# Eight gathers over 112 to 127 partitions, and 42 single-row transfers from SyncE, in a graph-layer kernel

## The chip, the cores and the metric

The kernel runs on one core of one Trainium2 chip. The metric is the device time of one execution in microseconds (us). A core has five engines that take their instructions from queues of their own: TensorE (PE; its weight loads are shown as PEld), VectorE (DVE), ScalarE (ACT), GpSimd (POOL) and SyncE (SP). They meet through semaphores. SP, ACT and POOL also issue the DMAs; a row with a "q" behind the engine's name (SPq, ACTq) is an instruction of that engine's queue that does no arithmetic: a register load, a DMA issue.

## The reference: what is computed

One layer of a graph network with 6250 nodes (96 features) and 100000 edges, sorted by their target:

```python
h = relu(layernorm(x))
node_feat = mlp(h, W_node, ...)                 # relu(h @ W + b), then normalised over all rows
edge_feat = mlp(edge_attr, W_edge, ...)         # 4 attributes -> 96, the same
message   = concat([h[row], h[col], edge_feat]) # row = source node, col = target node of an edge
message   = mlp(message, W_msg, ...)
agg       = segment_sum(message, col)
out       = x + agg + node_feat
```

Each edge needs the row of its source node. The sources are in no order, so 100000 rows of 384 bytes have to be fetched by index.

## The kernel before, in words

The edges are cut into 196 groups of four tiles of 128 edges. The kernel runs through these stages:

- **Set-up** (to about 85 us): the node rows are normalised, multiplied by the first part of the message weights and stored in HBM as `p_table`; the edge attributes are split and stored as `x_stack`. Then `q_table`, the same for the target nodes, is made.
- **Statistics pass** (`p1`, about 82 to 263 us): 98 units of two groups. For each unit SP loads a slice of `x_stack` into one of four buffers `xs` (L524), PE multiplies it (L918), ACT applies the relu (L761) and DVE gathers the statistics of the edge features (L1182). A loop is four units; loops 0 to 6 are written out first, then loops 7 to 23 (P1_LOOPS is 24), each with a call of `load_p1` (L548), then two units at the end.
- **Main pass** (about 283 to 971 us): 196 groups. For each, PE makes the edge part and the target part (L978), DVE adds the source rows (`add_gathered`, L1279), ACT applies the relu, PE sums the messages into a window of target nodes (L989), DVE adds the window to the result. SP issues four loads of `q_table` for each group (L596).
- **Tail** (971 us to the end): the message normalisation and the output.

Source rows come in four ways. Groups 0 to 11 (RAW is 12) are gathered from the input before `p_table` exists. POOL gathers nearly all others from `p_table`: `gather` (L635) issues one indirect DMA for each tile of 128 edges (`row_gather`, L641), each filling 128 partitions of one slot of the tile `ring`. The tile has room for 60 groups, fewer in the second half, and before POOL fills a slot again it waits until DVE has added the group that was in it (L666). After each group POOL waits until the gather of three groups earlier has landed (AHEAD is 3) and then counts up `gathered` (L670, L671), for which DVE waits (L1277). Groups 186 to 189 (NEAR) are made by matmuls (L1001), with their operands made by DVE (L1332). Groups 190 and 191 (FAR) are fetched one row at a time by ACT and SP into the tile `far`.

SP's share of these single rows is `load_far` (L532): for each partition it loads eight row numbers from `src_idx` into registers with one instruction (`far_indices`, L413), then issues one DMA of one row for each (L538). In loops 7 to 23 of the statistics pass it does nine such rows after each `load_p1` (L549 to L551), 153 in all; the rest come in the main pass. The order of each engine's work is fixed by the program; nothing is scheduled at run time.

The change touches `gather` and `row_gather` of POOL, the loops 7 to 23 of SP, and `add_gathered` of DVE.

Of the kernel before, what the change touches and what calls it, by code (L numbers as in the profile page):

```python
# [17 lines left out]
N, E, C, EF = 6250, 100000, 96, 4  # L18
P = 128
TILE = P  # L20
TPG = 4
# [27 lines left out]
RAW = 12  # L49
# [24 lines left out]
P1_PEELED = Q_LOOPS + RAW_LOOPS  # L74
# [16 lines left out]
HOT_BUFS = 4  # L91
NEAR_AT, NEAR_GAP = 106, 5
HOT_TURNS = (2, 2, 2, 1, 0)


W_GATHER, W_SCALES, W_DIAG = (8, 4), 9, 2
# [2 lines left out]
def graph_layer(nc, x_rows, x_nodes, x_t, src_cols, src_near, dst_cols, dst_rows, row_bases, tile_bases, edge_rows, packed, w_edge,  # L99
# [4 lines left out]
    p_table = nc.dram_tensor("p_table", (NP, C), fp32, kind="Internal").ap()  # L104
# [3 lines left out]
    with ExitStack() as ctx:  # L108
        def sb(name, shape, dt=fp32):
            return ctx.enter_context(nc.sbuf_tensor(name, shape, dt))  # L110

        def sem(name):
            return ctx.enter_context(nc.semaphore(name))


        ring = sb("ring", [P, RING * TPG * C])
# [26 lines left out]
        src_idx = sb("src_idx", [P, NTILES], i32)  # L143
# [108 lines left out]

        gather_done = [sem(f"gather_done{k}") for k in range(4)]
        gathered = sem("gathered")
        far_in = [sem(f"far_in{k}") for k in range(len(FAR))]
        stage_in = [sem(f"stage_in{c}") for c in range(PARTS)]
        cols_in = sem("cols_in")
# [52 lines left out]
        def at(i, j):  # L310

            return i + j // BODY, j % BODY
# [8 lines left out]
        def wait(eng, s, value):  # L321

            if not isinstance(value, int) or value > 0:
                eng.wait_ge(s, value)

        def tiles(i, j):
            return LAST_TILES if isinstance(i, int) and num(i, j) == NG - 1 else TPG
# [21 lines left out]
        def far_before(g):  # L349

            return sum(f <= g for f in NEAR + FAR)

        def slot(g):

            return g if g < RING else g - RING if g < RING + MID else (g - RING - MID) % LATE

        def slot_freed(g):

            return g + 1 - (RING if g < RING + MID else MID if g < RING + MID + LATE else LATE)

        def pool_groups():

            return [g for g in range(RAW, NG) if g not in NEAR + FAR]
# [19 lines left out]
        def near_turns(g):  # L383

            tile, turn = divmod(g - NEAR_AT, NEAR_GAP)
            if not 0 <= tile < NEAR_T:
                return []
            first = tile * HOTS + sum(HOT_TURNS[:turn])
            return list(range(first, first + HOT_TURNS[turn]))

# [27 lines left out]
        def p1_quads(i, k):  # L418

            if not isinstance(i, int) or i >= Q_LOOPS:  # L420
                return []
            u = 4 * i + k
            return [q for q in (u, u + 1) if q < NQ and (q == u or u == 4 * Q_LOOPS - 1)]
# [16 lines left out]
        def quad(q):  # L440

            return min(4, NB - 4 * q) if q < NQ else TPG

        def rows_of(q):

            return zn[:, 4 * q:4 * q + quad(q), :] if q < NQ else raw[:, (q - NQ) * TPG:(q - NQ + 1) * TPG, :]
# [42 lines left out]
        def _(sp):  # L489
# [29 lines left out]
            def load_p1(i, units=4):  # L519
                for k in range(units):  # L520
                    u = i * 4 + k

                    wait(sp, p1_lin, u - 3)
                    sp.dma_start(xs[0:KROWS, k, :], x_stack[0:KROWS, bass.ts(u, 2 * GROUP)]).then_inc(p1_x[k], 16)  # L524
                if isinstance(i, int) and 0 < i <= Q_LOOPS:

                    for q in [q for j in range(4) for q in p1_quads(i - 1, j)]:
                        sp.wait_ge(q_kept, q + 1)
                        sp.dma_start(q_table[512 * q:512 * q + 128 * quad(q), :].rearrange("(b p) c -> p b c", p=P),
                                     rows_of(q)).then_inc(q_stored, 16)  # L530

            def load_far(n):  # L532

                nonlocal far_nodes
                p, t = FAR_BY_ACT + n // FAR_T, n % FAR_T
                if t == 0:
                    far_nodes = far_indices(mybir.EngineType.SP, p)
                sp.dma_start(far[p:p + 1, t * C:(t + 1) * C], p_table[bass.ds(far_nodes[t], 1), :]).then_inc(  # L538
                    far_in[t // TPG], 16)

            far_nodes = None
            for i in range(P1_PEELED + 1):
                load_p1(i)
# [2 lines left out]
            sp.wait_ge(z_ready, N_LN + N_RAW)  # L546
            for i in range(P1_PEELED + 1, P1_LOOPS):
                load_p1(i)  # L548
                for n in range(FAR_P1):  # L549
                    if n // 9 == i - P1_PEELED - 1:  # L550
                        load_far(n)  # L551
# [23 lines left out]
            with sp.If(outside < 1):  # L575
# [9 lines left out]
                for g in range(NG):  # L585
                    i, j = at(0, g)
                    if g % 2 == 0:
                        load_edges(g // 2 + 2)
                        _, at_node = nc.values_load_multi_w_load_instructions(  # L589
                            bases[0:1, NG + g * TPG:NG + (g + 2) * TPG], [mybir.EngineType.SP], min_val=0,  # L590
                            max_val=N - 1,
                            skip_runtime_bounds_check_because="a node of an edge, below N by the kind of input")
# [7 lines left out]
                    for c in part_step(g, -2):  # L600
                        sp.wait_ge(pre_added, RING)
                        wait(sp, low_made, c + 1 - STAGES)
                        rows = p_table[c * PART_B * P:min((c + 1) * PART_B, NN) * P, :]
# [29 lines left out]
        @block.gpsimd  # L633
        def _(pool):
            def gather(g, table, done):  # L635

                for t in range(tiles(0, g)):
                    tile = g * TPG + t
                    row_gather(slot(g) * TPG + t, table, src_idx[:, tile:tile + 1], done)

            def row_gather(tile, table, idx, done):  # L641
                nc.gpsimd.indirect_dma_start(  # L642
                    out=ring[:, tile * C:(tile + 1) * C], out_offset=None, in_=table,
                    in_offset=bass.IndirectOffsetOnAxis(ap=idx, axis=0)).then_inc(done, 16)

            pool.wait_ge(src_first, 16)
            for g in range(RAW):
                gather(g, x_rows, raw_done[g // RAW_CHUNK])

            pool.sem_inc(gathered, RAW)  # L650
            pool.wait_ge(src_in, 16)
            pool.wait_ge(p_stored, 16 * NQ)
            pool.wait_ge(flag_ready, 1)
            outside = pool.value_load(flag[0:1, 0:1], min_val=0, max_val=2 * P)
            with pool.If(outside < 1):
                by_pool = pool_groups()
                for n in range(len(by_pool) + AHEAD):
                    if n < len(by_pool):
                        g = by_pool[n]
                        if g == node_slot:  # L660

                            pool.wait_ge(q_stored, 16 * NQ)
                        if g == splits_slot:

                            pool.wait_ge(stack_stored, 16 * len(STACK))
                        wait(pool, pre_added, slot_freed(g))  # L666
                        gather(g, p_table, gather_done[n % 4])
                    m = n - AHEAD
                    if m >= 0:
                        pool.wait_ge(gather_done[m % 4], 64 * (m // 4) + 16 * tiles(0, by_pool[m]))  # L670
                        pool.sem_inc(gathered, 1)  # L671
            with pool.Else():
                pool.wait_ge(q_stored, 16 * NQ)

                pool.wait_ge(p_kept, NQ + RAW)
                with pool.Fori(0, NG) as g:
                    pool.wait_ge(gen_turn, g + 1)
                    pool.wait_ge(gen_dst, g * 32 + 32)
                    pool.sem_inc(gen_claimed, 1)
                    for t in range(TPG):  # L680
                        row_gather(t, p_table, src_idx[:, t:t + 1], gen_rows)
                        row_gather(TPG + t, q_table, gen_i[:, t:t + 1], gen_rows)
# [377 lines left out]
        def _(dve):  # L1060
# [187 lines left out]
            with dve.If(outside < 1):  # L1248
# [14 lines left out]
                def add_gathered(i, j):  # L1263

                    i, j = at(i, j)
                    if not exists(i, j):
                        return
                    g, n = num(i, j), tiles(i, j) * C
                    dve.wait_ge(pre_summed, g + 1)
                    if g in NEAR:  # L1270
                        dve.wait_ge(near_made, (g - NEAR[0] + 1) * TPG)
                        rows = near[:, (g - NEAR[0]) * (TPG * C):(g - NEAR[0] + 1) * (TPG * C)]
                    elif g in FAR:
                        dve.wait_ge(far_in[g - FAR[0]], 16 * P * TPG)
                        rows = far[:, (g - FAR[0]) * (TPG * C):(g - FAR[0] + 1) * (TPG * C)]
                    else:
                        dve.wait_ge(gathered, g + 1 - far_before(g))  # L1277
                        rows = ring[:, slot(g) * (TPG * C):slot(g) * (TPG * C) + n]
                    V.tensor_tensor(pc[:, j % 2, 0:n], pc[:, j % 2, 0:n], rows, ALU.add).then_inc(pre_added, 1)  # L1279

# [190 lines left out]
```

## Time and profile before

| What | Value |
|---|---|
| Device time, median of 2 runs | 986.18 us (985.56 to 986.81) |
| Profiled execution, first to last instruction (its span; no other time of it is listed) | 989.9 us |
| PE busy | 773.9 us (78%) |
| DVE busy | 662.5 us (67%) |
| ACT busy | 380.2 us (38%) |
| POOL busy | 717.1 us (72%) |
| Mean granted TensorE clock | 0.910 of full speed |

The page of the profile gives busy times, the DMA queues, the chain of work that ended last, and groups of instructions. Times in the trace count from the first instruction. Register loads and DMA issues of a queue are not counted as busy, so SP has no busy time at all, and what it does is read from its timeline and from the chain.

### The profile page before, as it was taken

To read this page: it belongs to the slowest core of one execution; us is meant where nothing else is said; L and a number is where in the kernel's file an instruction comes from. 1 tells how busy PE (TensorE), PEld (TensorE's weight loads), DVE (VectorE), ACT (ScalarE), POOL (GpSimd) and SP (SyncE) were. 2 spreads that over 40 slices of the span, in tenths; PEclk is the share of its full clock that TensorE was granted. 3 is DMA by queue.
4 is the path that set the end of the run, shared out by engine and by line. 5 is a ranking of instruction groups with operands and counts; after the bars stand their busy time and mean duration, and the time that the engine had idled before them with its cause. 6 is when DMAs were issued, how large, how long until landed. Compare 5 with 4: busy or idle time off the path is not lost.

```text
span 989.9 us, 21860 instructions
## 1 busy us (share of the span) xinstructions
PE 773.9 (78%) x4750; PEld 622.5 (63%) x4822; DVE 662.5 (67%) x1590; ACT 380.2 (38%) x648; POOL 717.1 (72%) x762
## 2 busy tenths in 40 slices
PE   1744695666438888888878888989999899899998
PEld 1714472222138777777777777777777778777784
DVE  7667868788835555555577775666767766766665
ACT  2743597666413333333344443222222222222230
POOL 6777777777777777777777777777777777777730
PEclk9856798556559999999999999999999999999999
DMA  9476523333543333333444433333333323332313
GB/s 294 119 269 179 132 72 75 81 80 80 131 104 74 72 73 73 76 73 72 91 102 92 100 72 83 66 64 77 64 66 75 67 64 76 64 66 64 67 42 98
DMA packets 102661, 91.31 MB, mean 92 GB/s; under 512 B 73637, under 2 KB 78389, under 8 KB 102408
## 3 DMA queue, kind: packets, MB, share of 16 engines
q1 hardware_dynamic: 76144, 51.04, 19.6%
q0 software_dynamic: 24256, 37.31, 17.6%
q10 hardware_dynamic: 2136, 1.62, 0.6%
q8 instruction: 39, 0.64, 0.3%
q14 instruction: 86, 0.70, 0.3%
HBM read 72.00 MB, written 14.54 MB: 87 GB/s over the span
## 4 chain that ended last, share of the span: by engine, by line
SPq 29%; PE 29%; issue 13%; DVE 11%; ACTq 7%; ACT 5%; DMA 4%; DVEq 1%
SPq L596 15%; PE pd L989 9%; PE pb L1001 7%; ACTq L823 5%; PE pc L978 4%; DVE ring L1332 4%; SPq L538 4%; SPq L589 4%; PE pc L876 3%; SPq L524 2%; ACTq L413 2%; SPq L580 2%; DMA big_a<-zeros 2%; PE pa L918 1%; DMA xs<-x_stack 1%
## 5 line engine op out<-in xcount | busy, mean ns | idle before, releaser
L642 POOL DMA_INDIRECT ring<-p_table,src_idx x710 | 671.2, 945 | 216.5 <-issue 194.9
L989 PE MATMUL pd<-hm 128*97 128x193 f32 x1564 | 292.8, 329 | 0.0
L978 PEld LDWEIGHTS pc<-w3q,r_sb 128*128 128x128 f32 x1564 | 201.4, 194 | 101.8 <-issue 50.2
L978 PE MATMUL pc<-w3q,r_sb 128*128 128x96 f32 x1564 | 210.1, 278 | 64.5 <-issue 30.7
L989 PEld LDWEIGHTS pd<-hm 128*97 128x97 f32 x1564 | 246.0, 166 | 3.4
L799 ACT ACTIVATE r_sb<-pa 128x512 f32<-128x512 f32 x196 | 116.7, 596 | 274.2 <-issue 173.3
L1285 DVE TENSOR_TENSOR gram<-gram,pd 97x97 f32<-97x97 f32 x196 | 50.2, 256 | 174.6 <-PE pd L989 166.6
L809 ACT ACTIVATE hm<-pc 128x384 f32<-128x384 f32 x196 | 96.1, 490 | 181.6 <-DVE pc L1279 173.2
L1182 DVE BATCH_NORM_STATS2 edge_st<-r_sb 96x512 f32 (+1 forms) x196 | 121.5, 675 | 35.6 <-ACT r_sb L761 34.2
L1279 DVE TENSOR_TENSOR pc<-pc,ring 128x384 f32<-128x384 f32 x194 | 108.4, 559 | 43.2 <-PE pc L978 42.8
L1001 PE MATMUL pb<-ring 128*128 128x288 bf16 x784 | 112.4, 287 | 21.7 <-DVE ring L1332 21.7
L1258 DVE TENSOR_TENSOR hm<-hot_n,pb 128x384 f32<-128x384 f32 x196 | 107.8, 550 | 29.2 <-issue 26.4
L1332 DVE TENSOR_TENSOR ring<-ring,pb 128x896 bf16<-128x896 f32 x112 | 117.0, 1080 | 0.5 <-issue 0.2
L1001 PEld LDWEIGHTS pb<-ring 128*128 128x128 bf16 x784 | 69.0, 98 | 55.0 <-DVE ring L1332 40.0
L918 PE MATMUL pa<-xs,we_stack 128*97 128x512 bf16 x98 | 43.2, 535 | 54.4 <-DMA xs<-x_stack 44.9
L761 ACT ACTIVATE r_sb<-pa 96x1024 f32<-96x1024 f32 x49 | 50.0, 1021 | 41.8 <-PE pa L918 28.6
L918 PEld LDWEIGHTS pa<-xs,we_stack 128*97 128x97 bf16 x98 | 11.4, 158 | 80.2 <-ACT r_sb L761 48.2
L642 POOL DMA_INDIRECT ring<-in_x_rows,src_idx x48 | 45.7, 952 | 18.0 <-issue 14.0
L964 PE MATMUL pa<-xs,we_stack 128*128 128x512 bf16 x126 | 48.4, 384 | 10.8 <-DMA xs<-x_stack 10.8
L761 ACT ACTIVATE r_sb<-pb 96x1024 f32<-96x1024 f32 x49 | 49.9, 1019 | 5.9 <-DVE edge_st L1182 5.5
L1290 DVE TENSOR_TENSOR big_a<-big_a,pd 97x96 f32 x196 | 48.7, 248 | 0.0
L918 PE MATMUL pb<-xs,we_stack 128*97 128x512 bf16 x98 | 42.9, 532 | 3.6 <-ACT r_sb L761 3.5
(125 smaller groups left out, 477.9 us busy)
## 6 DMA issues: line engine op xcount, KB each, us to landing
w3q<-q_table SPq DMA_DIRECT2D x782, 11.2 KB
ring<-p_table,src_idx POOLq DMA_INDIRECT x710
ln_buf<-p_table ACTq DMA_DIRECT2D x704, 0.4 KB
xs<-x_stack SPq DMA_DIRECT2D x98, 72.0 KB
x_stack<-ring SPq DMA_DIRECT2D x6, 980.0 KB, 5.6
xs<-x_stack SPq DMA_DIRECT2D x98, 60.0 KB
ln_buf<-p_table SPq DMA_DIRECT2D x320, 0.4 KB
ring<-in_x_nodes SPq DMA_DIRECT2D x5, 480.0 KB, 10.8
```

What stands on the lines that cost most here:

```text
L596: sp.dma_start(w3q[M1:M1 + TWIN, j, t, :], q_table[bass.ds(at_node[g % 2 * TPG + t], TWIN), :]).then_inc(q_in[j], 16)
L642: nc.gpsimd.indirect_dma_start(out=ring[:, tile * C:(tile + 1) * C], out_offset=None, in_=table, in_offset=bass.IndirectOffsetOnAxis(ap=id ...
L761: nc.scalar.activation(r_sb[0:C, k % 2, :], (pa, pb)[k % 2][0:C, :, :].rearrange("c a b -> c (a b)"), ACT.Relu).then_inc(p1_relu, 1)
L799: nc.scalar.activation(r_sb[:, j % 2, 0:n], pa[:, j % 2, 0:n], ACT.Relu).then_inc(edge_relu, 1)
L918: last = nc.tensor.matmul((pa, pb)[k % 2][0:M1, half, :], we_stack[:, 0:M1], xs[:, k, half * GROUP:(half + 1) * GROUP], start=True, stop=True)
L978: last = nc.tensor.matmul(pc[:, j % 2, t * C:(t + 1) * C], r_sb[:, j % 2, t * TILE:(t + 1) * TILE], w3q[:, j, t, :], start=True, stop=True)
L989: last = nc.tensor.matmul(pd[0:M1, j % 2, 0:HW], hm[:, j, t, WIN:HW], hm[:, j, t, :], start=(t == 0), stop=(t == n - 1))
L1001: last = nc.tensor.matmul(pb[:, 1, 0:3 * C], hot_at(n)[:, b, :], parts[:, block, :, :].rearrange("p s c -> p (s c)"), start=(block == 0), ...
L1182: last = V.bn_stats(edge_st[:, bass.ds(u * 2 + half, 1), :].rearrange("c a s -> c (a s)"), r_sb[0:C, k % 2, half * GROUP:half * GROUP + n])
L1258: V.tensor_tensor(hm[:, j, 0:n, 0:WIN], dst_at[:, g * TPG:g * TPG + n].unsqueeze(2).to_broadcast([P, n, WIN]), window_ramp.unsqueeze(1).to ...
L1279: V.tensor_tensor(pc[:, j % 2, 0:n], pc[:, j % 2, 0:n], rows, ALU.add).then_inc(pre_added, 1)
L1332: V.tensor_tensor(hot_at(n), near_f[:, tile // TPG % 2, tile % TPG * TILE:(tile % TPG + 1) * TILE] .unsqueeze(1).to_broadcast([P, HOT_B, T ...
```

## The change

The eight tiles of groups 12 and 13 (tiles 48 to 55), the first that POOL gathers from `p_table`, are gathered over 127, 126, 125, 124, 120, 112, 121 and 127 partitions in place of 128. The 42 rows that this leaves out are fetched by SP, each by a register load of one row number and a DMA of one row into the same place of `ring`: three in each of the loops 7 to 20 of the statistics pass, between `load_p1` and the nine rows of `load_far`. DVE waits for all 42 before it adds group 12.

```diff
+PART_ROWS = {RAW * TPG + t: rows for t, rows in enumerate((127, 126, 125, 124, 120, 112, 121, 127))}
+REST = [(tile, p) for tile, rows in PART_ROWS.items() for p in range(rows, P)]
...
+        rest_in = sem("rest_in")
...
+            def load_rest(tile, p):
+                g, t = divmod(tile, TPG)
+                at_row = slot(g) * TPG + t
+                _, at_node = nc.values_load_multi_w_load_instructions(
+                    src_idx[p:p + 1, tile:tile + 1], [mybir.EngineType.SP], min_val=0, max_val=N,
+                    skip_runtime_bounds_check_because="a node of an edge, below N by the kind of input")
+                sp.dma_start(ring[p:p + 1, at_row * C:(at_row + 1) * C], p_table[bass.ds(at_node[0], 1), :]).then_inc(
+                    rest_in, 16)
...
             for i in range(P1_PEELED + 1, P1_LOOPS):
                 load_p1(i)
+                for tile, p in REST[(i - P1_PEELED - 1) * 3:(i - P1_PEELED) * 3]:
+                    load_rest(tile, p)
                 for n in range(FAR_P1):
...
-                    row_gather(slot(g) * TPG + t, table, src_idx[:, tile:tile + 1], done)
+                    rows = PART_ROWS.get(tile, P)
+                    row_gather(slot(g) * TPG + t, table, src_idx[0:rows, tile:tile + 1], done, rows)
 
-            def row_gather(tile, table, idx, done):
+            def row_gather(tile, table, idx, done, rows=P):
                 nc.gpsimd.indirect_dma_start(
-                    out=ring[:, tile * C:(tile + 1) * C], out_offset=None, in_=table,
+                    out=ring[0:rows, tile * C:(tile + 1) * C], out_offset=None, in_=table,
...
                         dve.wait_ge(gathered, g + 1 - far_before(g))
+                        if g == RAW:
+                            dve.wait_ge(rest_in, 16 * len(REST))
```

## Rows read from the trace of the kernel before

**Rows 1.** The page: chain by engine, the costliest group, the gathers' DMA queue.
```profile
SPq 29%; PE 29%; issue 13%; DVE 11%; ACTq 7%; ACT 5%; DMA 4%; DVEq 1%
L642 POOL DMA_INDIRECT ring<-p_table,src_idx x710 | 671.2, 945 | 216.5 <-issue 194.9
...
q0 software_dynamic: 24256, 37.31, 17.6%
```
**Rows 2.** Chain that ended last, by line: 149 to 260, 285 to 560, 610 to 968 us.
```profile
by line: SPq L538 31.8%; issue 16.9%; SPq L524 16.6%; SPq L413 11.5%; DMA xs<-x_stack 9.1%; PE pa L918 7.9%; ACT r_sb L761 3.7%; PE pb L918 3.3%; ACTq L324 0.1%
...
by line: SPq L596 53.4%; issue 18.9%; SPq L589 12.7%; SPq L580 6.3%; SPq L567 3.2%; SPq L604 1.2%; DMA res<-in_x_t 0.9%; PE pc L978 0.6%; ACTq L823 0.5%; PE pd L989 0.5%; ACT r_sb L799 0.4%; DVE pc L1279 0.3%; DVE pb L1311 0.2%; DVE pb L130
...
by line: PE pb L1001 20.2%; PE pd L989 20.0%; ACTq L823 12.6%; issue 11.8%; DVE ring L1332 11.5%; PE pc L978 7.3%; ACTq L413 5.0%; ACT r_sb L799 2.4%; DVEq L1341 1.9%; DVE pc L1279 1.8%; DVE hm L1258 1.8%; DVE big_a L1290 1.2%; DVE gram L12
```
**Rows 3.** SP's timeline, 149 to 260 us: start us, us, instructions merged.
```profile
149.92 4.46 SPq L538 DMA_DIRECT2D ln_buf<-p_table  x9
154.43 1.67 SPq L524 DMA_DIRECT2D xs<-x_stack  x4
156.28 4.39 SPq L538 DMA_DIRECT2D ln_buf<-p_table  x9
...
168.90 4.75 SPq L538 DMA_DIRECT2D ln_buf<-p_table  x9
...
258.74 0.78 SPq L524 DMA_DIRECT2D xs<-x_stack  x2
```
**Rows 4.** SP's lines L538 and L413, 149 to 260 us: count, ns min/median/max.
```profile
L538 SPq DMA_DIRECT2D ln_buf<-p_table x153: 224/228/283, 149.9 to 258.4; - x153
...
L413 SPq TENSOR_LOAD <-src_idx x20: 775/796/846, 148.9 to 257.5; - x20
```
**Rows 5.** Waits, 149 to 260 us, of SP and of PE: us in total, times, longest.
```profile
SPq L524 <- PE pb L918: 0.3, 1, 0.3
...
PE pa L918 <- DMA xs<-x_stack: 26.8, 15, 2.5
```
**Rows 6.** Register loads of one value (SP, DVE) and of eight (ACT): ns min/median/max.
```profile
L574 SPq TENSOR_LOAD <-flag x1: 454/454/454, 281.8 to 281.8; - x1
...
L1341 DVEq TENSOR_LOAD <-bases x196: 299/304/324, 290.9 to 970.5; - x196
...
L413 ACTq TENSOR_LOAD <-src_idx x88: 570/826/939, 293.6 to 945.0; - x88
```
**Rows 7.** The chain in order of time, from the statistics pass to the main pass.
```profile
258.74 2.19 DMA xs<-x_stack
260.97 1.11 PE pa L918 x2
...
266.44 5.33 DVE sc L1198
...
279.85 1.77 DVE w3q L1224
...
282.70 0.37 SPq L580
```
**Rows 8.** POOL's timeline: first and last gather of groups 12 and 13, first of 60.
```profile
64.49 0.94 POOL L642 DMA_INDIRECT ring<-p_table,src_idx  x1 [0.30 <-issue]
...
73.23 0.94 POOL L642 DMA_INDIRECT ring<-p_table,src_idx  x1 [0.30 <-issue]
...
304.84 0.94 POOL L642 DMA_INDIRECT ring<-p_table,src_idx  x1 [0.30 <-issue]
```
**Rows 9.** DVE's timeline: L1279 adds groups 0, 12 and 185.
```profile
290.93 0.57 DVE L1279 TENSOR_TENSOR pc<-pc,ring 128x384 f32<-128x384 f32 x1 [7.87 <-PE pc L978]
...
324.52 0.57 DVE L1279 TENSOR_TENSOR pc<-pc,ring 128x384 f32<-128x384 f32 x1 [1.61 <-PE pc L978]
...
942.11 0.56 DVE L1279 TENSOR_TENSOR pc<-pc,ring 128x384 f32<-128x384 f32 x1
```
**Rows 10.** POOL's last gather of group 185, and the gathers' times to landing.
```profile
933.49 0.94 POOL L642 DMA_INDIRECT ring<-p_table,src_idx  x1 [0.31 <-issue]
...
DMA to landing us min/median/max: 2.4/3.7/11.2
```
**Rows 11.** The chain in order of time: the last store of `x_stack` parts, the first load.
```profile
74.32 3.93 DMA x_stack<-ring
...
81.56 3.94 DMA xs<-x_stack
```

## The prediction

> **What bounds the kernel now.** The page comes first, and it misleads in one place: the costliest group by busy time is the gather on POOL, 710 times 0.945 us [rows 1], and since POOL issues one every 1.25 us from start to end, it looks like the bound. The chain that ended last says otherwise: of its 989.9 us, SP's queue and PE hold 29% each, and POOL does not appear [rows 1]. So I asked the chain stage by stage. In the loops of the statistics pass it lies on SP: single rows L538 32%, loads of `xs` L524 17%, register loads L413 12%. From 285 to 560 us it is SP again, with the loads of `q_table`. From 610 us it is mostly PE, with ACT's and DVE's work between [rows 2].
>
> The stage that matters is the first, because the change puts its new transfers there. SP's timeline shows a strict alternation, nine single rows in 4.39 to 4.75 us, then four loads of `xs` in 1.67 us, with a period of 156.28 - 149.92 = 6.36 us, seventeen times, from 149.92 to 258.74 us [rows 3]. Is SP full there, or does it wait? The waits answer it: in 111 us SP's queue waited for another engine once, for 0.3 us, while PE stood 26.8 us waiting for `xs` [rows 5]. So SP sets the pace of the loops and everybody else has room. What SP does more in a loop makes the loop longer by as much.
>
> **The change part by part.**
>
> *The 42 single-row transfers on SP.* Each is one register load of one row number, then the address arithmetic and the DMA issue. The second part is in the trace: a run of nine rows takes 4.39 us [rows 3] and holds one register load of 0.796 us [rows 4]. Less that load, 0.03 us of gap behind it and the last issue's 0.23 us, eight steps remain in 3.33 us: 0.42 us a row. The issue alone is 0.228 us [rows 4]; the rest is address arithmetic and the gaps.
>
> The load of a single value from `src_idx` is nowhere in the trace, so it is bounded. Below: DVE's one-value load, 0.304 us. Above: SP's own load of eight values, 0.796 us [rows 4]. Between them SP's only one-value load took 0.454 us, but behind a wait and not behind a DMA issue, while ACT's loads of eight values, which stand in different surroundings, spread from 0.570 to 0.939 us [rows 6]. The nearest row is SP's own 0.454 us; as these loads stand behind DMA issues I add 0.1 us and take 0.55 us. So one row costs 0.55 + 0.03 + 0.42 = 1.00 us, and 42 rows 42.0 us; with the two ends it is 42 x 0.754 = 31.7 us and 42 x 1.25 = 52.5 us. The Trainium skill has a harder floor: the page "DMA: Bandwidth & Descriptors", section "Latency and other measured facts", puts the floor of a register load from memory at about 600 ns. Rows 6 break it as a floor, so the measurement decides; by it the 42 rows would be 42 x 1.05 = 44.1 us, an estimate.
>
> Some runs of nine are longer, 4.75 us in place of 4.39 [rows 3]: four of the seventeen, 0.36 us each, a gap that comes back at regular distances in SP's program. The program grows by 168 instructions (four for each row) on 545 (153 x 3 + 66 + 20), so about one more, 0.4 us. Together 42.4 us, three rows (3.0 us) in each of fourteen loops, which go from 6.36 us to about 9.4.
>
> *Is any of it covered?* Not in the loops, as SP has no idle time to put it in. Behind them the chain goes on without slack: the last load of `xs` at 258.74 us, its matmul, the statistics on DVE (L1198, 5.33 us), the scales, and at 282.70 us SP starts the main pass [rows 7]. Nothing there is due at a fixed time. In the main pass the work of SP, ACT, PE and DVE is tied to the group's number, so it slides as a whole. Only POOL keeps a clock of its own. It is ahead: it gathers group 12 at 64.49 us [rows 8], and DVE adds it at 324.52 [rows 9]. At 304.84 us it reuses the slot of group 0 for group 60 [rows 8], which DVE frees at 291.5 [rows 9]; with the main pass 42.4 us later POOL will stand there for about 29 us, a new wait that costs nothing. Behind POOL's wait are its own next gathers alone, and the margin at the far end grows: the last tile of group 185 is issued by 934.4 us and lands 2.4 to 3.7 us later [rows 10], 4 us or more ahead of its use at 942.11 [rows 9]. POOL gives up 29 us and its consumer 42. So none of the 42.4 us comes back.
>
> *The eight smaller gathers.* 42 rows of 128 x 8 fewer. At the very most POOL's 0.945 us fall in proportion, 42 / 128 x 0.945 = 0.3 us in all, and POOL is not on the chain: nothing. They may also take longer, with no row to tell; POOL's wait at group 60 covers that up to 29 us.
>
> *Their transfers beside the last store.* The gathers of groups 12 and 13 are issued from 64.49 to 74.2 us [rows 8], and the chain runs through the last store of `x_stack` at 74.32 us (3.93 us) [rows 11]. A gather now takes 17.6% x 16 x 989.9 us / 758 = 3.7 us of engine time [rows 1], shared by 16 DMA engines. If the last gather's share all queued on one of them, the store's part there would end up to 3.7 us later. Without a row that shows it I take 0 and keep 3.7 for the upper end. Here the Trainium skill has a rule that speaks against the change: the page "DMA: Bandwidth & Descriptors", section "Why a DMA increments its semaphore by 16 and not by 1", splits a transfer over the largest k up to 16 that divides its slowest dimension, so 127 partitions sit on one engine. No row shows such a transfer; by the rule the sum would be up to 3.7 us more.
>
> *The wait for the 42 rows on DVE* stands ahead of the add of group 12. The last of the rows is issued in loop 20, three loops before the pass ends, and group 12 comes over 60 us after that pass [rows 7, 9]. It costs nothing.
>
> **The sum.** 42.4 us. On the profiled execution, 989.9 + 42.4 = 1032.3 us; that execution stands 3.7 us over the median of the two runs shown, so against the median 986.2 + 42.4 = 1028.6, say 1029 us.
>
> **The rivals.**
>
> *Not slower: the rows hide in the statistics pass.* That is so if the loop's pace comes from the ACT and DVE steps behind PE, with the four buffers of `xs` as cover for SP. It decides from the point where SP has 3 us spare in a loop of 6.36. The time would be 986 us. For it speaks only that four buffers are there; against it PE's 26.8 us of waiting for `xs` and SP's 0.3 us [rows 5]: the buffers are empty, not full. Chance 0.04. If even the register loads were free, 42 x 0.42 = 17.6 us would be left, which is within 2%.
>
> *POOL becomes the bound.* If a gather over an odd number of partitions were much slower to issue, POOL would be late for the whole main pass. It must first lose the 29 us that it would stand at group 60, and then the 4 us and 13 us of margin that remain to it, some 46 us over eight gathers: 5.8 us each, six times the present 0.94. At 10 us more for each it would be 80 - 46 = 34 us on top, 1063 us. Nothing in the profile speaks for it but that no such gather is there. Chance 0.02.
>
> *The change does not do what it says.* The counts add up (1 + 2 + 3 + 4 + 8 + 16 + 7 + 1 = 42), and all fall in loops 7 to 20. Chance 0.01, about the present time.
>
> **How the numbers follow.** The forecast, SP's extra work in full, has 0.93. Its bounds are 31.7 us and 52.5 + 0.4 + 3.7 = 56.6 us, thus 1018 to 1043 us; a little wider, 1017 to 1044, holds 0.85 or so. A measurement of this kernel can tell about 2% (20 us) from no change. All of the forecast lies beyond that, so slower has 0.93 + 0.02 = 0.95; of the other 0.05, 0.04 goes to within 2% and 0.01 to faster.
>
> **What would show it.** In the changed profile, SP's timeline should show three transfers into `ring` between the loads of `xs` and the nine rows, each about 1.0 us after the last, loops of 9.4 us, and the first load of the main pass (282.7 now) at about 325 us. The one-value register load would show its price at once. POOL should have one long wait for DVE at group 60, and the time from the start of the main pass to the end should stay as it is, 707 us. The prediction is wrong if SP's loops stay near 6.4 us, if POOL appears on the chain, or if the main pass gets shorter.

## The result and the profile after

The changed kernel takes 1030.33 us (1029.96 and 1030.70), the kernel before 986.18 us: a ratio of 1.0446, with a 95% interval of 1.0415 to 1.0476. It is 44 us slower; 1029 us was forecast. The profiled execution took 1029.96 us and has a span of 1028.1 us.

The page of the changed kernel: chain by engine, then the costliest group (its line is now L659).

```profile
PE 30%; SPq 29%; issue 14%; DVE 11%; ACTq 8%; ACT 5%; DMA 3%; DVEq 1%
...
L659 POOL DMA_INDIRECT ring<-p_table,src_idx x710 | 674.6, 950 | 240.4 <-issue 180.9
```

The shares look like those of before [rows 1], though the kernel is 44 us longer: a chain in percent does not show where time was added. The idle time ahead of the gathers does, 240.4 us in place of 216.5: POOL now stands somewhere. SP's timeline in the loops, start us and length us, to be held against [rows 3]:

```profile
157.41 1.67 SPq L529 DMA_DIRECT2D xs<-x_stack  x4
159.84 2.25 SPq L552 DMA_DIRECT2D ring<-p_table  x3
162.28 4.40 SPq L543 DMA_DIRECT2D ln_buf<-p_table  x9
166.73 1.68 SPq L529 DMA_DIRECT2D xs<-x_stack  x4
```

Three transfers into `ring` have come between, and a loop takes 166.73 - 157.41 = 9.32 us in place of 6.36. The 1.67 us for `xs` and the 4.40 us for nine rows are what they were. Lines L549 and L552 of the changed kernel, in ns min/median/max, give the price of one row:

```profile
L549 SPq TENSOR_LOAD <-src_idx x42: 501/516/569, 148.9 to 275.3; - x42
...
L552 SPq DMA_DIRECT2D ring<-p_table x42: 262/278/283, 149.6 to 276.0; - x42
```

The register load of one value from `src_idx`, which no row before showed, takes 0.516 us (the median of 42). POOL's timeline in the changed kernel has the eight gathers, one row each, and the first ordinary one behind them:

```profile
63.81 2.56 POOL L659 DMA_INDIRECT ring<-p_table,src_idx  x1 [0.30 <-issue]
66.68 0.99 POOL L659 DMA_INDIRECT ring<-p_table,src_idx  x1 [0.30 <-issue]
67.97 1.20 POOL L659 DMA_INDIRECT ring<-p_table,src_idx  x1 [0.30 <-issue]
69.47 1.29 POOL L659 DMA_INDIRECT ring<-p_table,src_idx  x1 [0.30 <-issue]
71.07 0.98 POOL L659 DMA_INDIRECT ring<-p_table,src_idx  x1 [0.31 <-issue]
72.36 0.96 POOL L659 DMA_INDIRECT ring<-p_table,src_idx  x1 [0.30 <-issue]
73.62 1.01 POOL L659 DMA_INDIRECT ring<-p_table,src_idx  x1 [0.30 <-DMA ring<-p_table,src_idx]
74.94 2.58 POOL L659 DMA_INDIRECT ring<-p_table,src_idx  x1 [0.30 <-issue]
77.82 0.95 POOL L659 DMA_INDIRECT ring<-p_table,src_idx  x1 [0.30 <-issue]
```

None is shorter than the ordinary 0.945 us [rows 1], and the two over 127 partitions take 2.6 us. Together they cost POOL 4 us more. What POOL waited for in the changed kernel (us in total, times, longest):

```profile
POOL ring L659 <- DVE pc L1298: 27.7, 13, 24.1
```

The longest, 24.1 us, is the new wait at group 60 until DVE has freed the slot of group 0; before, that gather went through at 304.84 us without one [rows 8]; now it is issued at 331.39 us.

The loops are also where nearly all the time went. Since the profile of before is of a long execution, I compare with a second profile of the kernel before (span 985.6 us, below). From the first load of `xs` in loop 7 to the last of the pass it is 113.3 us before and 155.5 us after, 42.2 us more; the rest of the span differs by 0.3 us in all.

### The profile page after: what moved, and what is told of

Read it like the earlier page. It is cut to its first block, busy times and chain, and to the rows that moved or that the text cites. A ratio compares the mean times of both kernels' runs of the same rounds, so it can differ in the third digit from the quotient of the medians.

```text
span 1028.1 us, 22028 instructions
## 1 busy us (share of the span) xinstructions
PE 777.0 (76%) x4750; PEld 624.9 (61%) x4822; DVE 662.7 (64%) x1590; ACT 379.7 (37%) x648; POOL 720.3 (70%) x762
## 4 chain that ended last, share of the span: by engine, by line
PE 30%; SPq 29%; issue 14%; DVE 11%; ACTq 8%; ACT 5%; DMA 3%; DVEq 1%
SPq L612 11%; PE pd L1006 11%; PE pb L1018 7%; PE pc L995 6%; ACTq L840 5%; SPq L543 4%; DVE ring L1351 4%; SPq L605 3%; PE pc L893 3%; SPq L529 2%; SPq L549 2%; ACTq L418 2%; DMA big_a<-zeros 2%; SPq L418 2%; SPq L596 2%
## 5 line engine op out<-in xcount | busy, mean ns | idle before, releaser
L659 POOL DMA_INDIRECT ring<-p_table,src_idx x710 | 674.6, 950 | 240.4 <-issue 180.9
L935 PE MATMUL pa<-xs,we_stack 128*97 128x512 bf16 x98 | 46.0, 566 | 96.6 <-DMA xs<-x_stack 88.6
L935 PEld LDWEIGHTS pa<-xs,we_stack 128*97 128x97 bf16 x98 | 11.8, 164 | 123.2 <-issue 91.7
L659 POOL DMA_INDIRECT ring<-in_x_rows,src_idx x48 | 45.5, 948 | 17.5 <-issue 14.3
## 6 DMA issues: line engine op xcount, KB each, us to landing
w3q<-q_table SPq DMA_DIRECT2D x782, 11.2 KB
```

The lines of the kernel that those rows point to most:

```text
L659: nc.gpsimd.indirect_dma_start(out=ring[0:rows, tile * C:(tile + 1) * C], out_offset=None, in_=table, in_offset=bass.IndirectOffsetOnAxis( ...
L935: last = nc.tensor.matmul((pa, pb)[k % 2][0:M1, half, :], we_stack[:, 0:M1], xs[:, k, half * GROUP:(half + 1) * GROUP], start=True, stop=True)
```

## The experiments

My theory after the result: SP's issue time for the 42 rows is the loss, and the gathers add little. The rivals: the uneven gathers carry a part of the 44 us, through POOL or through their transfers; or a single-row transfer has a price of its own, whatever SP does for it.

**The single rows alone.**

```diff
-                    rows = PART_ROWS.get(tile, P)
+                    rows = P
...
-                sp.dma_start(ring[p:p + 1, at_row * C:(at_row + 1) * C], p_table[bass.ds(at_node[0], 1), :]).then_inc(
+                sp.dma_start(spare[n:n + 1, :], p_table[bass.ds(at_node[0], 1), :]).then_inc(
```

> Half of the change: SP makes all 42 single-row loads in loops 7 to 20, but into a spare tile that nobody reads, and POOL gathers 128 partitions as before. Theory (SP's issue time alone lengthens the statistics pass): the 42 rows cost 42 x 1.0 us again, so the time is that of the changed kernel, 1030 us within 3, with loops of 9.3 us. Rival (the smaller gathers, or the wait for the rows, cost part of it): 986 us, or clearly under 1025.

Measured: 1026.84 us (1025.5 to 1028.0), ratio 1.0409 (1.0378 to 1.0441). The loops take the same 155.5 us as in the changed kernel, from the first load of loop 7 to the last of the pass. So SP's rows alone account for about 40 of the 44 us. The value is a little under what was expected (1027 to 1033), and 3 to 4 us are left for the gathers.

**The uneven gathers alone**, and **all eight over 127 partitions**.

```diff
-                for tile, p in REST[(i - P1_PEELED - 1) * 3:(i - P1_PEELED) * 3]:
-                    load_rest(tile, p)
...
+            sp.dma_start(ring[112:P, RAW * TPG * C:(RAW + 2) * TPG * C],
+                         x_rows[0:128, :].rearrange("(p t) c -> p (t c)", t=8)).then_inc(rest_in, 16)
```

> The other half: the eight gathers over 112 to 127 partitions, without any single-row load; the places of the 42 rows are filled by one plain transfer of other rows ahead of the gathers, so the sums of 42 edges differ. Theory: the gathers add about 4 us to POOL's time, which stays inside the margin of about 4 to 6 us at group 185, so 986 us within 3. Rival (the gathers cost a part of the 44 us): over 992 us. It also says, with five rounds, where the kernel before stands.

> As the run with the gathers alone, but all eight over 127 partitions (eight rows filled by a plain transfer). In the changed kernel such a gather held POOL for 2.56 and 2.58 us in place of 0.94, so POOL would be 8 x 1.63 = 13 us later all along. Theory (POOL has a margin of some 4 to 6 us at group 185 when nothing delays the main pass): POOL comes onto the chain at the last groups and the time is 986 + 13 - 5 = 992 to 996 us. Rival (POOL's margin is larger, it never gets onto the chain): 986 us within 2. Rival (the 2.6 us were a disturbance and not the 127): 986 us, and gathers of 0.94 us.

Measured: 992.86 us, ratio 1.0064 (1.0039 to 1.0089), and 998.14 us, ratio 1.0120 (1.0093 to 1.0146). Both are above what the theory gave: the gathers are not free when the rows of SP are gone, and with eight of 2.54 us the kernel loses 11.4 us. The step that failed is POOL's margin, which I had put at 4 to 6 us. A profile of a second execution of the kernel before shows why.

> The kernel before once more, for a profile of an execution nearer its median; the one shown has a span of 989.9 us, about 5 us over that of the others. If the changed kernel lost 44 us by the times but only 38 us between the two profiles because of that one execution, this profile has a span near 985 us, the same loops of 6.36 us in the statistics pass, and POOL's margin at group 185 is about 1 us in place of 6. Rival (the profiles are alike, and the 6 us come from outside the span): about 990 us again.

Its span is 985.6 us, as the first case said. POOL's last gather of group 185 and DVE's add of that group in this execution:

```profile
935.48 0.94 POOL L642 DMA_INDIRECT ring<-p_table,src_idx  x1 [0.30 <-issue]
...
938.09 0.57 DVE L1279 TENSOR_TENSOR pc<-pc,ring 128x384 f32<-128x384 f32 x1 [1.08 <-issue]
```

The add comes 1.67 us after the last gather is issued (936.42 us), where it was 7.7 us in the execution that I had predicted from [rows 9, 10]. POOL's signal for group 185 comes 1.5 us after the issue. So POOL has no margin in this execution, whose time of 987.39 us lies close to the median: the kernel before ends POOL and the main pass within about 1 us of each other. One more execution is all that shows it directly; the two runs above agree with it. In the execution profiled first the main pass reached group 185 some 4 us later (942.11 for 938.09 us) and POOL issued its last gather 2 us earlier (933.49 for 935.48 us), and that alone gave POOL its 6 us.

**The gathers at a later place.** As the gathers alone, but for groups 20 and 21 (`PART_ROWS = {(RAW + 8) * TPG + t: ...`).

> As the run with the gathers alone, but the eight gathers over 112 to 127 partitions are those of groups 20 and 21, some 40 us after the last store of x_stack (42 rows filled by a plain transfer, so the sums of 42 edges differ). Theory (the uneven gathers cost twice: their transfers hold up the end of the set-up by about 2 us, and POOL is 4 us later at the end): the first matmul of the statistics pass comes as early after the last store as before (11 to 12 us, not 13 to 14), and the time is POOL's 4 us less its margin: 988 to 990 us. Rival (the set-up has no part in it, POOL alone counts): 993 us, as with the gathers alone. Rival (only the set-up counts): 987 us.

Measured: 993.95 us, ratio 1.0060 (1.0044 to 1.0076). The theory (988 to 990) missed, and "POOL alone" (993) is right for the time. The end of the set-up tells both apart all the same. The last store of `x_stack` and the first load of `xs` on the chain, start and length, first in the run with the rows alone (gathers over 128):

```profile
71.86 3.97 DMA x_stack<-ring
...
79.10 4.53 DMA xs<-x_stack
```

then in the changed kernel:

```profile
72.33 4.07 DMA x_stack<-ring
...
80.64 4.99 DMA xs<-x_stack
```

and with eight gathers over 127:

```profile
72.22 4.86 DMA x_stack<-ring
...
83.93 6.95 DMA xs<-x_stack
```

and with the gathers at the later place:

```profile
74.14 4.15 DMA x_stack<-ring
...
81.85 3.55 DMA xs<-x_stack
```

From the start of the store to the landing of the load it is 11.8, 13.3, 18.7 and 11.3 us (before: 11.2 [rows 11] and 12.1 us in the second profile; gathers alone 14.1). In all profiles of these kernels it is 11.2 to 12.1 us where no uneven gather runs beside the store (nine profiles) and 13.2 to 14.7 us where the gathers over 112 to 127 partitions, or eight over 123, do (four). The uneven gathers do hold up the set-up, by about 2 us, and by 7 us when all are over 127 partitions. In the changed kernel this is on the chain. The times on the clock of the trace hide it: the store itself starts anywhere from 70.3 to 74.3 us, so loop 7 begins no later in the changed kernel (145.83 us) than in the first profile of before (145.81), and 2.3 us later than in the run with the rows alone (143.54). With the gathers alone it does not count, as POOL is late by more: at the later place the hold-up is gone, and the time is no shorter.

POOL's 4 us are not 6.5 us, though. In the run with the later gathers, the last gather of group 185 and its add:

```profile
939.15 0.94 POOL L659 DMA_INDIRECT ring<-p_table,src_idx  x1 [0.30 <-issue]
...
944.24 0.57 DVE L1299 TENSOR_TENSOR pc<-pc,ring 128x384 f32<-128x384 f32 x1 [4.88 <-POOLq L689]
```

The issue ends 3.7 us later than in the second profile of before (940.09 for 936.42 us), and the add comes 4.15 us behind it, not 1.67: DVE waits 4.88 us for POOL's queue (L689). So 2.5 us come from the signal. In every kernel the signal comes about 1.5 us after a group's last gather, but mostly about 4.0 us at each 26th group (a few other groups are late too, at changing places): 37, 63, ... 167 in the kernel before, 29, 55, ... 159, 185 with the uneven gathers. They push a late signal onto group 185, at which POOL has no margin. I tried to move it away with 40 fulfilled waits in POOL's program:

```diff
+            for _ in range(40):
+                pool.wait_ge(src_first, 16)
             pool.sem_inc(gathered, RAW)
```

> As the run with the eight uneven gathers at groups 20 and 21, plus 40 waits on POOL's queue that are long fulfilled, early in its program (42 rows filled by a plain transfer, so the sums of 42 edges differ). In the runs so far the signal that a group has landed comes 1.5 us after its last gather, but 4.0 us at every 26th group, and in the kernels with the uneven gathers that falls on group 185, the one without margin. Theory (it goes by the place in POOL's program, and 6.5 us were POOL's 4.1 plus these 2.4): the late signals move by six or seven groups to about 178 or 179, and the time falls to 991 to 992 us. Rival (the late signal comes from the groups or the gathers themselves): group 185 again, 994 us.

Measured: 992.34 us, ratio 1.0046 (1.0028 to 1.0064), not to be told from the run before, and group 185 was late again, with 4.0 us. The 40 waits stand in the trace as 19 more instructions on POOL's queue, some four groups' worth and not the six or seven that were meant; the late groups did not move by one. So the theory that it goes by the place in POOL's program falls. With all eight gathers over 127 partitions, in a program of the same length as with the gathers alone, the late groups were 102, 128, 154, 180, so it goes with the gathers made; what it is stays open.

**Register loads shared.** Eight gathers over 123 partitions, and one register load of eight row numbers for each of five partitions.

```diff
+                if tile == RAW * TPG:
+                    _, rest_nodes = nc.values_load_multi_w_load_instructions(
+                        src_idx[p:p + 1, tile:tile + 8], [mybir.EngineType.SP], min_val=0, max_val=N,
```

> All eight gathers over 123 partitions, and the 40 rows left over fetched by SP with one register load of eight row numbers for each partition, thus five register loads in place of 42, otherwise as the changed kernel. Theory (register load and issue add up on SP): 40 x 0.42 + 5 x 0.83 = 21 us over before, 1007 us within 3. Rival (each single-row transfer costs 1.0 us whatever loads its number): 40 us over, 1026 us.

Measured: 1009.23 us (1006.4 to 1011.9), ratio 1.0222 (1.0187 to 1.0257). That is 22.5 us over before with 40 rows, where the changed kernel loses 44 with 42. About half of the loss was register loads. It fits the theory (21 us, and about 1.5 us at the set-up) and not the rival.

**No register load at all.** The same 42 transfers from fixed row numbers.

```diff
-                _, at_node = nc.values_load_multi_w_load_instructions(
...
+                row = 37 * (tile - RAW * TPG) + p
+                sp.dma_start(ring[p:p + 1, at_row * C:(at_row + 1) * C], p_table[row:row + 1, :]).then_inc(
```

> As the changed kernel, but the 42 single rows are taken from fixed row numbers, without a register load or address arithmetic (the sums of 42 edges differ). Theory (register load 0.54 us, address arithmetic 0.15 us and issue 0.3 us add up on SP's queue): 42 x 0.3 to 0.35 us = 13 to 15 us, and 2 to 4 us for the uneven gathers at the end of the set-up, so 1002 to 1006 us. Rival (what costs is the transfer itself and not what SP does for it): 1026 to 1030 us.

Measured: 1001.93 us, ratio 1.0147 (1.0125 to 1.0168), 14.4 us over before, at the lower edge of the theory. SP's timeline shows the price:

```profile
156.25 0.84 SPq L550 DMA_DIRECT2D ring<-p_table  x3
157.27 4.41 SPq L543 DMA_DIRECT2D ln_buf<-p_table  x9
...
163.45 0.86 SPq L550 DMA_DIRECT2D ring<-p_table  x3
```

Three issues take 0.84 to 0.86 us, 0.29 us a row, and a loop 163.45 - 156.25 = 7.20 us, 0.84 us more than before. So of 1.00 us a row, some 0.55 us is the register load with its gap, 0.15 us address arithmetic and 0.29 us the issue; SP's queue shows no time for the transfer itself beyond its issue.

**Fewer rows on SP than before.** If SP's loops cost time one for one, fewer rows should win some.

```diff
-FAR_P1 = 9 * (P1_LOOPS - P1_PEELED - 1)
+FAR_P1 = 7 * (P1_LOOPS - P1_PEELED - 1)
...
-                    if n // 9 == i - P1_PEELED - 1:
+                    if n // 7 == i - P1_PEELED - 1:
```

> The kernel before with seven single rows of group 190 and 191 in each of loops 7 to 23 in place of nine, the 34 others moved into the main pass: SP has less to do in the loops. Theory: the loops go from 6.4 us to about 5.4, where DVE's statistics (5.4 us busy a loop) take over, so the main pass starts 14 to 16 us earlier; but then POOL, whose margin is small, sets the end, and the kernel gains 1 to 5 us only: 982 to 986 us, with waits of DVE for POOL at the last groups. Rival (POOL has room, SP's loops are all that counts): 971 us. Rival (the rows moved make the main pass longer): over 990 us.

Measured: 987.50 us, ratio 0.9996 (0.9984 to 1.0007): nothing, where the theory gave 1 to 5 us. Yet the loops fell to about 5.5 us, and the main pass starts at 261.2 us, 18.7 us earlier than in the second profile of before. Two views of that run: the chain from 800 to 965 us by line, and what DVE waited for in the main pass (us in total, times, longest):

```profile
by line: POOL ring L642 35.3%; issue 21.7%; DMA ring<-p_table,src_idx 12.6%; PE pd L989 10.7%; PE pc L978 5.7%; PE pb L1001 4.1%; ACTq L823 2.3%; DVE ring L1332 2.0%; ACTq L413 1.1%; PE pa L949 1.0%; PE pa L964 1.0%; ACT r_sb L799 0.9%; DVE
...
DVE pc L1279 <- POOLq L671: 15.5, 7, 3.0
```

POOL has come onto the chain, and DVE waits 15.5 us for it. The rival, that the 34 rows moved into the main pass eat the gain there, explains the smaller part: DVE adds group 0 18.8 us earlier than in the second profile of before (268.70 for 287.52 us), group 140 still 14.3 us earlier (734.36 for 748.64), and group 185 2.1 us (935.95 for 938.09). Some 4 us are gone by group 60, which may be the moved rows; 12 us go behind group 140, where DVE waits for POOL. A delay of SP's loops costs nearly in full, a gain gives nothing: from the balanced point the kernel can only lose on either side alone.

**A version that relieves both.** POOL's groups 192 to 195 come 9 to 15 us early in that run while 185 has no margin, so the six groups that POOL does not gather stand too late. They are moved two (and three) groups earlier, with seven rows a loop, and two groups earlier alone.

```diff
-FAR = tuple(range(NG - BODY - 2, NG - BODY))
+FAR = tuple(range(NG - BODY - 2 - 2, NG - BODY - 2))
```

> The kernel before with seven single rows in each of loops 7 to 23 (as in the run before this) and the six groups that POOL does not gather placed two groups earlier, 184 to 189 in place of 186 to 191, so that POOL gathers six groups behind them and not four. Theory (two sides end together, POOL and the main pass; in the run with seven rows POOL set the end at group 185, while its groups 192 to 195 came 9 to 15 us early): the last group that binds is 183, two groups earlier, whose signal comes 10 us earlier, and two more groups follow it at 2.6 us each, so about 5 us less: 982 us within 2. Rival (the main pass alone sets the end): 987 us as with seven rows.

> The same, three groups earlier (183 to 188). Theory: the binding group is 182, another 5 us of POOL's time earlier and one group of 2.6 us more behind it, until POOL's last group itself binds (its signal at about 955 us, and some 22 us of tail behind its add): 979 to 981 us. Rival: 987 us.

> The kernel before with its nine single rows a loop, and only the six groups placed two earlier. Theory (before, the main pass and POOL end within about 1 us of each other, so relieving POOL alone gains next to nothing): 985 to 987 us. Rival (POOL alone sets the end of the kernel before): 981 us.

Measured: 981.12 us, ratio 0.9927 (0.9900 to 0.9955), with two groups and seven rows; 981.52 us, ratio 0.9934 (0.9910 to 0.9959), with three; 987.15 us, ratio 0.9989 (0.9970 to 1.0009), with two groups alone. The first beats both kernels, by 0.7% and by 4.8%. Moving the groups alone gains nothing, nor do the fewer rows alone; together they gain 6 us. Three groups gave no more than two, a little short of the forecast.

## Why the prediction was right, and where it was not

**SP sets the pace of the loops, and every added microsecond counts.** Right: 42.2 us more in the loops, 42.4 us forecast; loops of 9.32 us, about 9.4 forecast. The rows alone reproduce it. That "none of the 42.4 us comes back" is off by 1 us: DVE's adds lie 43.4 us behind the second profile of before up to group 184 and 42.4 us from group 188 on, as its add of group 185 no longer waits for POOL (the 1.08 us above).

**The price of a row.** The register load was put at 0.55 us between 0.304 and 0.796, and took 0.516 us; the whole row 1.00 us forecast, and (161.835 - 159.845) / 2 = 0.995 us between issues measured. The nearest row, SP's own 0.454 us [rows 6], was the right one to start from. That the sum is so close is partly luck: the load was 0.03 us shorter than put, and the rest of the row as much longer, since the issue took 0.278 us and not the 0.228 of [rows 4]. The floor of about 600 ns that the Trainium skill gives ("DMA: Bandwidth & Descriptors", "Latency and other measured facts") does not hold here: all 42 loads took 0.501 to 0.569 us.

**The slide of the main pass.** From the first load of the main pass (323.04 us, forecast about 325) to the end it takes 705.1 us in the changed kernel and 705.7 us in the second profile of before. The forecast 707 us were those of the long execution.

**POOL's wait at group 60.** 24.1 us, 29 forecast. Right in kind: POOL had lost 4 us on the uneven gathers by then, and the wait took them up, as the prediction said it would.

**POOL's margin before.** Wrong. "4 us or more ahead of its use" was read from the one profile there was; a second execution has 0.1 us between signal and add. This is the step of the prediction that failed. In the forecast case this did not matter, since the main pass slid by ten times as much and POOL's margin grew (14.4 us between signal and add of group 185 in the changed kernel). It would have mattered for the gathers alone, which cost 6 us and not nothing, and it makes "POOL is not on the chain" a statement on one execution.

**The gathers' transfers beside the last store.** The term was taken as 0 with 3.7 us as its upper end; it measured about 2 us (13.2 to 14.7 us from store to load, for 11.2 to 12.1). Within the range, but mis-sized. The rule of the Trainium skill on the largest k up to 16 ("DMA: Bandwidth & Descriptors", "Why a DMA increments its semaphore by 16 and not by 1"), by which the prediction gave up to 3.7 us more, was the better guide.

**The sum against the profiled execution.** 1032.3 us of span were forecast from 989.9; measured 1028.1, because the 989.9 were 4 to 5 us over the usual. Against the second profile it is 1028.1 - 985.6 = 42.5 us; by the medians of the times 44.1 us. The difference of 1.6 us is within what executions of these kernels spread (984.4 to 992.9 us for the kernel before). That 1029 lies so near 1030.3 is partly luck too: the 2 us of the set-up that were taken as 0 and the 1 us that came back at group 185 were both left out.

## What to carry to other kernels

Before asking what a step costs, ask whether the queue that issues it waits for anybody in that stage: a queue with 0.3 us of waits in 111 us has no room, and here each instruction on it was paid in full, register loads most of all (0.516 us each), so one load of eight values is better than eight loads. A margin of a few microseconds read from one profiled execution is not a margin until a second execution shows it too. Where two engines end together, a change that relieves one of them shows nothing; move work on both before you judge.

## What the runs showed of the hardware

The issue of an indirect gather on POOL depends on the number of partitions, and not in the direction of fewer rows: 112 partitions 0.96 us, 120 0.98, 126 0.99, 121 1.01, 125 1.20, 124 1.29, 127 2.56 and 2.58, and 123, in the run with shared loads, 1.41:

```profile
64.66 1.41 POOL L662 DMA_INDIRECT ring<-p_table,src_idx  x1 [0.30 <-issue]
```

The page "DMA: Bandwidth & Descriptors" of the Trainium skill, section "Why a DMA increments its semaphore by 16 and not by 1", says that a transfer, some direct copies excepted, runs on the largest k up to 16 that divides its slowest dimension. By that rule k is 16, 15, 14, 11, 5, 4, 1 and 3 in the order above; the issue time rises as k falls, without an exception, and the trace agrees with the rule. The packets on the gathers' queue agree too: from 62 to 92 us the changed kernel's trace has 16 packets of seven rows (112 partitions in 16 shares), 18 of nine rows (the 14 shares of 126 partitions and the ends of the four of 124) and five of three rows (the ends of the five shares of 125); in the run with all eight over 127, each such gather is a string of packets of eleven rows with one packet of six at its end. The late signal at each 26th group, 4.0 us after the last gather in place of 1.5, was not expected either, and its cause was not found.
